# Projecting the second sequence inside the attention, and dividing by the softmax denominators there

## The diff under test

project_phase and denominators_phase are gone. The first sequence's four segments are projected at the head of attention_phase, before the constants are loaded; the second sequence's four are cut into 28 pieces that stand between the first 42 units of job 0's maxima. In every quarter VectorE takes the reciprocal of the whole num tile, SyncE moves the rows of reciprocals onto the rows of numerators, GpSimd multiplies, and SyncE stores only the 16 rows per head. VectorE's and GpSimd's programs are unrolled over the jobs; the output projection reads two dense halves in place of four padded groups. The experts' first bias moves from ScalarE's list of later loads to the front of the output projection. The attention's small buffers hold the projection's tiles until they are needed.

```diff
-def attention_phase(nc, qk_parts, v_rows, shift_rows, ctx_rows, ident_f, ident_b, tri_st, tri_ts, later=()):
...
+        if e > GS and e % GS == 2 and e // GS >= 2:
+            q, t = steps[e // GS - 2]
+            if t == (q + 1) * SB_PER_QUAD - 1:
+                schedule.append(("inverse", q))
     schedule += [("values", NSTEP - 1), ("norm", QUADS - 1)]
+    INVERSE_AT = 2 * GS
     schedule.insert(turn_at, ("turn", 0))
-    only_max = [("max", u) for u in range(len(m_units))] + [("turn", 0)]
+    only_max, pieces = [], [("qk", c) for c in range(3)] + [("v", a) for a in range(4)]
+    parts = [(kind, x, n) for n in range(EARLY, 2 * EARLY) for kind, x in pieces]
+    for u in range(len(m_units)):
+        only_max.append(("max", u))
+        if u % 3 != 2 and parts:
+            only_max.append(parts.pop(0))
+        for n in range(EARLY, 2 * EARLY):
+            if u == ((n - EARLY) * len(pieces) + 3) * 3 // 2 + 4:
+                only_max.append(("rest", n))
+    only_max.append(("turn", 0))
...
-        num = s.sb("num", [P, 2, SEG])
+        post = s.sb("post", [P, 6, SEG])
+        num, inv, spread = post[:, 0:2], post[:, 2:4], post[:, 4:6]
...
+        hi, mid, lo = (s.sb(n, [P, 2, 3, SEG], BF16) for n in ("hi", "mid", "lo"))
+        rest = prob[:, 0:6].rearrange("p (u c) n -> p u c n", c=3)
+        w_q = prob[:, 6].rearrange("p (k n) -> p k n", n=D)
+        w_kv = prob[:, 7, 0:KD * P].rearrange("p (k n) -> p k n", n=P)
+        xin = post[:, 2:6].rearrange("p (u k) n -> p u k n", k=KD)
...
+                def spread_inverses(j, q):
+                    sp.wait_ge(inv_done, j * QUADS + q + 1)
+                    for m in range(GS):
+                        sp.dma_start(spread[m * 32:m * 32 + HD, q % 2], inv[m * 32 + HD:(m + 1) * 32, q % 2]
+                                     ).then_inc(inv_moved[q % 2], 16)
+
                 def store(j, q):
                     b_, g_ = j // GROUPS, j % GROUPS
-                    sp.wait_ge(num_done, j * QUADS + q + 2)
-                    sp.dma_start(ctx_rows[g_, :, bass.ds(b_ * SEQ + q * SEG, SEG)] if isinstance(j, int) else
-                                 ctx_rows[bass.ds(g_, 1), :, bass.ds(b_ * SEQ + q * SEG, SEG)]
-                                 .rearrange("o p n -> (o p) n"), num[:, q % 2]).then_inc(out_stored[q % 2], 16)
-
+                    at = g_ % 2 * GS * HD
+                    sp.wait_ge(scaled, j * QUADS + q + 1)
+                    for m in range(GS):
+                        sp.dma_start(ctx_rows[g_ // 2, at + m * HD:at + (m + 1) * HD, bass.ds(b_ * SEQ + q * SEG, SEG)],
+                                     num[m * 32:m * 32 + HD, q % 2]).then_inc(out_stored[q % 2], 16)
+
+                def load_x(n):
+                    if n >= 2:
+                        sp.wait_ge(v_done, n - 1)
+                    sp.dma_start(xin[:, n % 2], xT.rearrange("(k p) n -> p k n", p=P)[:, :, bass.ds(n * SEG, SEG)]
+                                 ).then_inc(x_in[n % 2], 16)
+
+                def store_parts(n):
+                    u = n % 2
+                    for part, (buf, done) in enumerate(((hi, hi_done), (mid, mid_done), (lo, lo_done))):
+                        sp.wait_ge(done, n + 1)
+                        sp.dma_start(qk_parts[part].rearrange("(c p) n -> p c n", p=P)[:, :, bass.ds(n * SEG, SEG)],
+                                     buf[:, u]).then_inc(part_stored[u], 16)
+                    sp.wait_ge(v_copied, n + 1)
+                    sp.dma_start(v_rows.rearrange("(a p) n -> p a n", p=P)[:, bass.ds(n * 4, 4), :],
+                                 vout[:, u].rearrange("p (a d) -> p a d", d=64)).then_inc(part_stored[u], 16)
+
+                sp.dma_start(w_q, wq.rearrange("(k p) n -> p k n", p=P)).then_inc(w_in, 16)
+                load_x(0)
+                sp.dma_start(w_kv, wkv.rearrange("(k p) n -> p k n", p=P)).then_inc(w_in, 16)
+                load_x(1)
+                for t, d in consts:
+                    sp.dma_start(t, d).then_inc(consts_in, 16)
+                for n in range(EARLY):
+                    load_x(n + 2)
+                    store_parts(n)
+                for u in range(2):
+                    sp.wait_ge(part_stored[u], 64 * (EARLY // 2))
                 load(0, 0)
-                load(1, 1)
-                load(2, 2)
+                for n in range(EARLY, 2 * EARLY):
+                    store_parts(n)
+                    if n + 2 < 2 * EARLY:
+                        load_x(n + 2)
+                        load(n - EARLY + 1, n - EARLY + 1)
+                for u in range(2):
+                    sp.wait_ge(part_stored[u], 64 * EARLY)
 
                 def run(jm, je, um, ue):
+                    if je:
+                        spread_inverses(je - 1, QUADS - 1)
+                        store(je - 1, QUADS - 1)
+                        if je - 1 + NB < NG:
+                            load(je - 1 + NB, (ue - 1) % NB)
                     if je is not None:
                         for q in range(QUADS - 1):
+                            spread_inverses(je, q)
                             store(je, q)
                     if jm is not None:
                         shift(jm, um)
-                    if je is not None:
-                        store(je, QUADS - 1)
-                        if je + NB < NG:
-                            load(je + NB, ue)
 
 
                 for r in range(NG + 1):
                     run(r if r < NG else None, r - 1 if r else None, r % NB, (r - 1) % NB)
+                spread_inverses(NG - 1, QUADS - 1)
+                store(NG - 1, QUADS - 1)
...
+                def begin(n):
+                    before = n - 2 if n <= EARLY else n - 1
+                    if before >= 0:
+                        pe.wait_ge(rest_done, before + 1)
+                        pe.wait_ge(v_copied, before + 1)
+                    pe.wait_ge(x_in[n % 2], n // 2 * 16 + 16)
+
...
                 pe.sem_inc(pv_done, 2)
-                pe.wait_ge(consts, 3)
+                pe.wait_ge(w_in, 32)
+                for n in range(EARLY):
+                    for c in range(3):
+                        piece_qk(n, c)
+                    for a in range(4):
+                        piece_v(n, a)
+                pe.wait_ge(filled, 1)
+                pe.wait_ge(consts_in, 16 * len(consts))
+                pe.wait_ge(rest_done, EARLY)
+                pe.wait_ge(v_copied, EARLY)
...
+
+                def split(n):
+                    u = n % 2
+                    act.wait_ge(qk_done, n + 1)
+                    if n >= 2:
+                        act.wait_ge(part_stored[u], 64 * (n // 2))
+                    act.activation(hi[:, u], qk_ps(n), ACT.Copy).then_inc(hi_done, 1)
+                    act.wait_ge(v_done, n + 1)
+                    act.activation(vout[:, u], v_ps(n), ACT.Copy).then_inc(v_copied, 1)
+                    act.wait_ge(rest_done, n + 1)
+                    act.activation(mid[:, u], rest[:, u], ACT.Copy).then_inc(mid_done, 1)
+
+                for n in range(2 * EARLY):
+                    split(n)
...
-                def run(jm, je, um, ue):
+                def scale(j, q):
+                    pool.wait_ge(inv_moved[q % 2], (j * (QUADS // 2) + q // 2 + 1) * 16 * GS)
+                    pool.tensor_tensor(num[:, q % 2], num[:, q % 2], spread[:, q % 2], ALU.mult).then_inc(scaled, 1)
+
+                def run(jm, je):
                     if je is not None:
                         for n in range(NSTEP):
-                            if steps[n][1] >= steps[n][0] * SB_PER_QUAD:
+                            q, t = steps[n]
+                            if t >= q * SB_PER_QUAD:
                                 future(je, n)
-
-                groups(pool.Fori, run)
+                            if t == (q + 1) * SB_PER_QUAD - 1 and je * QUADS + q > 0:
+                                scale(je - (q == 0), (q - 1) % QUADS)
+
...
+                    if n >= 2:
+                        pool.wait_ge(part_stored[n % 2], 64 * (n // 2))
+                    pool.tensor_tensor(lo[:, n % 2], rest[:, n % 2], mid[:, n % 2], ALU.subtract).then_inc(lo_done, 1)
+                unrolled(run)
+                scale(NG - 1, QUADS - 1)
 
...
-                    if not (isinstance(j, int) and j == 0):
+                    if j:
...
-                def run(jm, je, um, ue):
-                    for kind, n in order(jm, je):
+                for n in range(EARLY):
+                    residue(n)
+
+                def inverse(j, q):
+                    dve.wait_ge(num_done, j * QUADS + q + 2)
+                    dve.reciprocal(inv[:, q % 2], num[:, q % 2]).then_inc(inv_done, 1)
+
+                def run(jm, je):
+                    for at, (kind, n, *x) in enumerate(order(jm, je)):
+                        if je and at == INVERSE_AT:
+                            inverse(je - 1, QUADS - 1)
                         if kind == "max":
                             max_unit(jm, n)
```

(198 more changed lines are left out.)

38 lines of the change are left out of this document (9 added, 29 removed).

## The program it belongs to

```python
x = L0_attn_x                                   # (2, 2048, 256)
q = (x @ wq.T).reshape(b, s, 4, 4, 16)          # 4 groups of 4 heads, 16 wide
k = (x @ wk.T).reshape(b, s, 4, 16)
v = (x @ wv.T).reshape(b, s, 4, 16)
att = einsum('bsgmd,btgd->bgmst', q, k) / 4     # 4 = sqrt(16)
att = softmax(where(causal, -inf, att))
ctx = einsum('bgmst,btgd->bsgmd', att, v).reshape(b, s, 256)
x = layernorm(x + ctx @ wo.T)
# then a mixture of 8 experts, a Mamba layer and a ternary feed-forward,
# each with its residual and layernorm (not touched by the change)
```

## The kernel as it stood

| what | value |
|---|---|
| time, median of three runs | 2977.48 us |
| the profiled execution: its time, its span | 2974.97 us, 2973.3 us |
| first segment's projection begins on TensorE | 16.89 us |
| one projected segment (distance of two) | about 6.9 us |
| splitting a segment: VectorE, ScalarE, GpSimd | 1.76, 1.45 + 1.48, 3.10 us |
| job 0's maxima alone | 110.18 to about 212 us, clock 0.50 |
| between two jobs' shift stores | 111 to 112 us, once 121 us |
| TensorE, VectorE busy from 312 to 1060 us | 697.20, 514.37 of 748 us |
| one issue of a transfer on SyncE | about 0.45 us |
| denominators begin, output projection begins | 1109.58, 1119.28 us |
| output projection: first and second store | 1152.03, 1163.00 us |
| next phase's first load | 1248.30 us |

### Profiler output for the unedited kernel

The page is one execution under the profiler, slowest core; times in us unless marked ns, Lnnn a source line. Parts: engine busy times, 40 slices in busy tenths (PEclk is TensorE's granted clock), DMA queues, the critical chain, the costliest instruction groups (busy, mean ns, idle before and its releaser), DMA issues. The chain is left out here.

```text
span 2973.3 us, 36532 instructions
## 1 busy us (share of the span) xinstructions
PE 2247.6 (76%) x10426; PEld 1003.8 (34%) x10427; DVE 1932.8 (65%) x2199; ACT 1510.4 (51%) x2637; POOL 1094.2 (37%) x957
## 2 busy tenths in 40 slices
PE   7469999899999976619999343567877777777776
PEld 4113333333333215506666211122323233332334
DVE  1578778677777404412222435999999998989992
ACT  3006666666766770102222145666858576766441
POOL 2000101001101100040000328888888888888750
PEclk9559999999999997759999666677888888887778
DMA  6950303303300009751111633244342424251510
GB/s 182 113 239 12 42 10 39 39 8 42 41 8 13 13 15 231 183 181 32 32 32 32 208 111 100 65 121 109 76 127 59 121 57 120 57 146 46 128 43 14
DMA packets 172240, 241.32 MB, mean 81 GB/s; under 512 B 39963, under 2 KB 98811, under 8 KB 171148
## 3 DMA queue, kind: packets, MB, share of 16 engines
q1 hardware_dynamic: 161746, 209.11, 29.9%
q10 hardware_dynamic: 7250, 21.80, 1.9%
q0 software_dynamic: 3072, 8.39, 0.9%
HBM read 171.35 MB, written 67.90 MB: 80 GB/s over the span
## 5 line engine op out<-in xcount | busy, mean ns | idle before, releaser
L452 DVE TENSOR_REDUCE att_mx<-att_mx_ps 128x1 f32<-128x1024 f32 (+5 forms) x704 | 662.1, 978 | 227.4 <-PE att_mx_ps L315 147.5
L399 ACT ACTIVATE att_prob<-att_st_ps 128x512 f32<-128x512 f32 (+3 forms) x1280 | 600.5, 536 | 401.6 <-PE att_st_ps L345 391.7
L1870 POOL TENSOR_TENSOR ssm_h<-ssm_du_s,ssm_b_sb 128x512 f32<-128x512 f32 x512 | 636.8, 1272 | 178.9 <-DVE ssm_hc L1756 115.8
L1746 DVE TENSOR_TENSOR_SCAN ssm_h<-ssm_decay,ssm_carry,ssm_h 128x512 f32<-128x512 f32 x448 | 549.6, 1269 | 50.1 <-POOL ssm_h L1870 36.7
L1627 ACT ACTIVATE ssm_decay<-ssm_delta_s,ssm_a_neg 128x512 f32<-128x512 f32 x512 | 351.1, 688 | 333.8 <-DVE ssm_h L1746 316.8
L328 PE MATMUL att_mx_ps<-att_ka,att_qa 96*128 96x512 bf16 (+3 forms) x1280 | 384.9, 377 | 85.1 <-DVE att_mx L452 48.7
L426 POOL TENSOR_SCALAR_AFFINE_SELECT att_prob<-att_prob 128x512 f32<-128x512 f32 x128 | 81.5, 637 | 942.0 <-ACT att_prob L399 942.0
L345 PE MATMUL att_st_ps<-att_qa,att_ka 99*128 99x512 bf16 (+3 forms) x1280 | 381.4, 354 | 32.7 <-ACT att_prob L399 19.5
L358 PE MATMUL att_acc_ps<-att_prob,att_va 128*32 128x512 f32 (+3 forms) x2560 | 303.2, 543 | 5.0 <-POOL att_prob L426 5.0
L1756 DVE TENSOR_TENSOR ssm_hc<-ssm_h,ssm_c_ps 128x2048 f32<-128x2048 f32 x128 | 289.8, 2264 | 4.2 <-PE ssm_y_ps L1504 3.3
L1530 PE MATMUL ssm_f_ps<-ssm_xT,ssmw_w_in 128*128 128x512 f32 x256 | 156.5, 743 | 107.1 <-ACT ssm_sz L1664 53.4
(11 more groups left out here) (201 smaller groups left out, 2650.1 us busy)
## 6 DMA issues: line engine op xcount, KB each, us to landing
ssm_delta_s<-delta_rows SPq DMA_DIRECT2D x128, 256.0 KB, 4.6
ssm_du_s<-du_rows SPq DMA_DIRECT2D x128, 256.0 KB, 6.5
att_qa<-qk_parts SPq DMA_DIRECT2D x48, 256.0 KB, 9.7
moe_w<-in_ew ACTq DMA_DIRECT2D x1, 8192.0 KB, 23.3
ctx_rows<-att_num SPq DMA_DIRECT2D x32, 256.0 KB, 2.0
wo_num<-ctx_rows SPq DMA_DIRECT2D x8, 1024.0 KB, 9.5
wo_inv<-inv_rows SPq DMA_DIRECT2D x32, 256.0 KB, 11.5
moe_w<-in_ew SPq DMA_DIRECT2D x1, 8192.0 KB, 41.9
```

The costliest lines, as they stand in the source:

```text
L399: act.activation(prob[:, e % PRING, c0:SEG], st_ps[:, e % 3, c0:SEG], ACT.Exp, scale=HD ** -0.5).then_inc(exp_done, 1)
L452: dve.tensor_reduce(mx[:, heads[0]:heads[-1] + 1, i, int(t0 > 0)], src, AX.X, ALU.max).then_inc(mx_read, 1)
L1746: dve.tensor_tensor_scan(h[:, k % RING], decay[:, k % DRING], h[:, k % RING], 0.0 if first else carry[:, k:k + 1], ALU.mult, ALU.add).then ...
L1870: pool.tensor_tensor(h[:, k % RING], du_s[:, c % 2, j], b_sb[:, g], ALU.mult).then_inc(drive_done, 1)
```

## Expected

It took VectorE to limit the first 212.65 us, TensorE (over 90% busy) the attention jobs, and reciprocal loads to hold up the output projection. 2977 - 21 - 27 + 45 + 46 gave 3020, lowered to 3014 us, range 2970 to 3054.

## Measured

New time over old: 1.0318, so slower.

The changed kernel takes 3069.86 us (median; 3066.89 to 3077.88) against 2977.54 us for the kernel before, four runs each: ratio 1.0318, interval 1.0296 to 1.0339, so about 92 us slower. The profiled span is 3067.7 us against 2973.3 us.

A forecast was written before the change was run, and what follows sets the result against it.

The forecast's parts named there:

- The direction: Whole kernel: slower than the kernel before, chance 0.75; faster 0.2, within 0.2% 0.05.
- the two mechanisms: Attention jobs: reciprocals on VectorE between maxima stall TensorE, +45 us; the next job's shift leaves late, +46 us.
- The 6 us taken off the sum: Whole kernel: the sum of 3020 us lowered to 3014, as some reciprocals may hide.
- 1.6 us of TensorE stall: Attention jobs: each reciprocal of 3.35 us between maxima with a two-deep PSUM buffer stalls TensorE 1.6 us, 28 times, +45 us.
- The prediction's way to the other side: Attention jobs: reciprocals fit VectorE's idle time, TensorE's clock rises, only the late shift is paid: about 2960 us; faster 0.2.
- The second term, the late shift: Between jobs: the shift waits behind quarter 2's store, so next scores start about 6.6 us late, seven times, +46 us.
- both terms: Attention jobs: the reciprocals' TensorE stalls, +45 us, and the late shift, +46 us.
- Start to first shift: Before the attention jobs: constants and four projected segments leave the front, maxima start near 67 instead of 110.18; net -21 us.
- The stage of job 0's maxima: Before the first shift: four residues of 1.8 us on VectorE and some 15 us for interleaved projection matmuls given back.
- The last job's end with the division: End of the last job: the denominators' phase (about 10 us) goes but its chain reappears here, net 0.
- The output projection: After the attention jobs: reciprocal loads, the 2.3 us product and half of the matmuls go; net -27 us.
- the 4 MB bias ahead of its loads: Output projection: the 4 MB bias now loads ahead of it, counted within the net -27 us.

## Review

### Why the prediction was wrong

The main cause: the change puts reciprocals of 3.34 us each into VectorE's program between the row maxima that TensorE waits for, and it lets the next job's shift wait for the end of the current job. Cutting the reciprocals to one column took the changed kernel from 3069.86 to 2964.29 us, sending the shift first took it to 3002.5 us, and both together to 2900.55 us, which is 2.6% faster than the kernel before the change.

- The direction was right, slower, and so were the two mechanisms; the time, forecast at 3014 us within 2970 to 3054, came out above the range because both losses were sized too small. The 6 us taken off the sum for reciprocals that hide went the wrong way.
- The step that failed first is the term "1.6 us of TensorE stall" for each of 28 reciprocals, 45 us in all. Measured, they cost 102 us (3002.5 less 2900.55), 3.8 us for each of the 27 that stand among maxima, more than their own 3.34 us. Reciprocals of the same size at the same places, put into the kernel before with nothing waiting for them, cost 106 us. In two jobs with eight of them and no late shift, against two without either, TensorE waited 19.9 us longer for VectorE (27.2 against 7.3) and its matmuls took 9.5 us longer (220.93 against 211.41 us) at a mean granted clock of 0.96 instead of 1.00: 2.5 us of waiting and 1.2 us of slower matmuls for each.
- The prediction gave no working for its 1.6 us; it is about half of the reciprocal's 3.35 us, as if the two-deep buffer of the maxima covered the other half. VectorE was already busy 168 of 223 us in two jobs. In the trace TensorE ran out of work 2.1 us after a reciprocal began and went on only 1.1 us after it ended, when VectorE had read the next maximum and half of the buffer was free again. The Trainium skill, "TensorE: Matmul & The Clock Gate", section "Architectural detail: the array is 16× 32×32, not 1× 128×128", says that VectorE's queue is strictly first in, first out; the trace agrees, the next maximum starting at 514.26 us, just as the reciprocal of 511.00 ends (3.34 us later).
- That it is the length of one block and not VectorE's total work is shown by the split: four pieces of 0.94 us, one attention step apart, with the shift sent first, give 2915.28 us instead of 3002.5 (87 us less; 83 against the kernel before on each run's own chip) with VectorE about as busy, 191 against 193 us in two jobs. The prediction's way to the other side, that the reciprocals fit into VectorE's idle time (2960 us), thus nearly holds for pieces and not for whole ones; with the reciprocals cut to one column and only the late shift paid, the kernel took 2964.29 us.
- The second term, the late shift, was forecast at 6.6 us seven times, 46 us. Sending the shift first gave back 67 us. TensorE's seven waits for it are 7.7 to 9.5 us, 56.6 us in all; in the one at 464.70 us the two transfers took 5.2 us (459.52 to 464.70) where the prediction had about 4. In the 5 us after this wait (465 to 470 us) the mean granted clock was 0.52, that is nearly all at the 1.2 GHz level; that cost was left out of the sum.
- The lower clock was left out of both terms. Over two jobs it made the same matmuls 15.5 us longer (227.73 against 212.25 us). The Trainium skill, in the same page's section "A second HAM failure mode: psum-queue depth-cycling", describes TensorE idling briefly between groups of matmuls around PSUM buffers and losing throughput as its clock falls and recovers. The waits for the maxima's buffer agree: over two jobs the mean granted clock was 1.00 without the reciprocals and the late shift, and 0.96 with the reciprocals alone. With the late shift alone, which is a wait for a transfer, it was 0.96 as well, and with both 0.92.
- The gains were forecast well or too low. Start to first shift: -21 us forecast, -21.6 measured. The stage of job 0's maxima was stretched by 22.6 us where 22 were forecast (7 for VectorE's share in splitting four segments and 15 for the interleaved projection at a clock of 0.50), but this was in part luck: the mean clock there was 0.68, and 10.1 us were one wait of TensorE for the last segment's input, which the prediction did not have. The last job's end with the division: 0 forecast, -1.4 measured.
- The output projection was forecast at -27 us and gave -46.7: its stores came 6.7 us apart instead of 13.2. The first store stood 27.2 us after the phase's start against 32.8, so the 4 MB bias ahead of its loads, counted as a cost, took less than the missing loads gave back; what the bias costs alone was not measured.
- Summed: with 102 + 67 us of loss instead of 45 + 46, and 47 of gain instead of 27, the same sum gives 2977 - 21 - 47 + 102 + 67 = 3078 us, near the measured 3070.

### What to carry to other kernels

Moving work onto an engine with a quarter of its time free is not free when another engine waits for its short results through a shallow buffer: what counts is how long one added instruction blocks its queue, so cut it into pieces shorter than the buffer's slack and spread them. Here TensorE ran out of work 2.1 us after a reciprocal of 3.34 us began, and four pieces of 0.94 us gave 2915 us against 3002.5. When a store gets a new condition, look at what stands behind it in the same queue: here the next job's shift did, and one line moved was worth 67 us. Price stalls of TensorE above their length where the clock falls with them: here 19.9 us of waiting in two jobs came with 9.5 us of slower matmuls.

### What was not expected of the hardware

A reciprocal of 128x512 f32 takes VectorE 3.34 us, about 6.5 ns for a column, where its maxima over 1024 columns take about 1.2 us, 1.2 ns for a column; cut to 128 columns it takes 0.94 us, so four pieces cost 3.8 us. Four waits of 2.2 to 3.3 us in a job were enough to bring TensorE's mean granted clock from 1.00 to 0.96 over two jobs, though it fell beside some of them only. And TensorE's granted clock, 0.50 (the 1.2 GHz level) in the whole stage of maxima alone before the change, averaged 0.68 there once the projection's pieces stood between the maxima (51 to 191 us): 0.92 while most of the pieces ran (66 to 110.6 us), and 0.50 again after the last of them (150 to 191 us).
